# Graph layers over 100,000 nodes: feed-forward results of 40 groups stay in SBUF for the last pass, and two engines issue the setup's weight loads

### What is the reference?

```python
x = x + gat_block(relu(layernorm(x)), edges)
h = relu(layernorm(x))
# second block, on h:
z  = edge_attention(layernorm(h), edges)      # scattered over the nodes, gated
y  = h + z
h2 = layernorm(y) * ln2_g + ln2_b
y2 = y + gelu(h2 @ ffn_w1.T + ffn_b1) @ ffn_w2.T + ffn_b2
g  = mean(y2, axis=0)                         # over all nodes
s  = sigmoid(relu(g @ se_w1.T + se_b1) @ se_w2.T + se_b2)
out = x + y2 * s
```

### What was edited?

Of the 196 groups, the 40 with m from 155 to 194 leave `y2` in a new tile `kept` (128 x 40 x 512 elements, 80 KB in each partition) that lives through the last two passes. For these, `ffn_pass` issues no store, and `squeeze_and_out` issues no load of `y2` and multiplies out of `kept`. The counts of the semaphores are computed per group, so SyncE's and GpSimd's programs in `ffn_pass` and SyncE's in `squeeze_and_out` are now written out in full instead of as loops. In the setup, of the 32 weight loads SyncE issues every third (11, after its edge loads), and ScalarE the other 21, as soon as the same padding is written.

```diff
+KEPT = 40
+def is_kept(m, count):
+    return count - 1 - KEPT <= m < count - 1
+
+def loaded_or_stored(m, count):
+    return sum(1 for x in range(m) if x % SLOTS == m % SLOTS and not is_kept(x, count))
 ...
 def ffn_pass(nc, k):
+        def rows_made(st):
+            return k.kept[:, st.m - (NG - 1 - KEPT)] if is_kept(st.m, NG) else O[:, st.slot]
             def store(st):
+                if is_kept(st.m, NG):
+                    return
                 sp.wait_ge(y2_ready, st.m + 1)
-                if st.last:
-                    sp.wait_ge(y2_out[(st.m - 1) % SLOTS], 16 * ((st.m - 1) // SLOTS + 1))
                 sp.dma_start(k.rows_of(k.y2_t, st), O[:, st.slot]).then_inc(y2_out[st.slot], 16)
-            run_steps(sp, NG, [(0, load), (6, store)])
+            run_steps(sp, NG, [(0, load), (6, store)], loop=False)
 ...
-                rows = O[:, st.slot]
+                rows = rows_made(st)
-            run_steps(pool, NG, [(1, rsqrt2), (0, rsqrt1), (6, add_rows)])
+            run_steps(pool, NG, [(1, rsqrt2), (0, rsqrt1), (6, add_rows)], loop=False)
 ...
-                v.tensor_tensor(O[:, st.slot], Y[:, st.slot], pN[:, :].rearrange("p (j f) -> p j f", j=J), ALU.add).then_inc(y2_ready, 1)
+                v.tensor_tensor(rows_made(st), Y[:, st.slot], pN[:, :].rearrange("p (j f) -> p j f", j=J), ALU.add).then_inc(y2_ready, 1)
 ...
 def squeeze_and_out(nc, k):
                 sp.dma_start(X[:, st.slot], k.rows_of(k.x1_t, st)).then_inc(rows_in[st.slot], 16)
-                sp.dma_start(Y[:, st.slot], k.rows_of(k.y2_t, st)).then_inc(rows_in[st.slot], 16)
-            run_steps(sp, NG, [(0, load)])
+                if not is_kept(st.m, NG):
+                    sp.dma_start(Y[:, st.slot], k.rows_of(k.y2_t, st)).then_inc(rows_in[st.slot], 16)
+            run_steps(sp, NG, [(0, load)], loop=False)
 ...
-                v.tensor_tensor(O[:, s], Y[:, s], k.srow[:, :].unsqueeze(1).to_broadcast([P, J, P]), ALU.mult).then_inc(mults, 1)
+                y2 = k.kept[:, st.m - (NG - 1 - KEPT)] if is_kept(st.m, NG) else Y[:, s]
+                v.tensor_tensor(O[:, s], y2, k.srow[:, :].unsqueeze(1).to_broadcast([P, J, P]), ALU.mult).then_inc(mults, 1)
 ...
 # setup, SyncE:
-                for to, of in loads:
+                for to, of in loads[1::3]:
                     sp.dma_start(to, of, allow_slow_non_contiguous=True).then_inc(loaded, 16)
 # setup, ScalarE:
+                act.wait_ge(pads, 5)
+                for to, of in loads[0::3] + loads[2::3]:
+                    act.dma_start(to, of, allow_slow_non_contiguous=True).then_inc(loaded, 16)
                 act.wait_ge(turned, 1)
```

More of the change, by code:

```diff
@@ L1648, in store @@
             def store(st):
+                if is_kept(st.m, NG):
+                    return
                 sp.wait_ge(y2_ready, st.m + 1)
-                if st.last:
-                    sp.wait_ge(y2_out[(st.m - 1) % SLOTS], 16 * ((st.m - 1) // SLOTS + 1))
                 sp.dma_start(k.rows_of(k.y2_t, st), O[:, st.slot]).then_inc(y2_out[st.slot], 16)
-            run_steps(sp, NG, [(0, load), (6, store)])
+            run_steps(sp, NG, [(0, load), (6, store)], loop=False)
             for s in range(SLOTS):
-                sp.wait_ge(y2_out[s], 16 * ((NG - 1 - s) // SLOTS + 1))
+                sp.wait_ge(y2_out[s], 16 * sum(1 for x in range(s, NG, SLOTS) if not is_kept(x, NG)))
         @block.gpsimd
@@ L1721, in add_ffn @@
                 v.wait_ge(back_done, st.m + 1)
-                need(v, y2_out[st.slot], 16 * st.k)
+                if not is_kept(st.m, NG):
+                    need(v, y2_out[st.slot], 16 * loaded_or_stored(st.m, NG))
                 need(v, sum_done, st.m - 3)
-                v.tensor_tensor(O[:, st.slot], Y[:, st.slot], pN[:, :].rearrange("p (j f) -> p j f", j=J), ALU.add).then_inc(y2_ready, 1)
+                v.tensor_tensor(rows_made(st), Y[:, st.slot], pN[:, :].rearrange("p (j f) -> p j f", j=J), ALU.add).then_inc(y2_ready, 1)
             run_steps(v, NG, [(2, scale), (5, add_ffn), (1, centre), (0, take)], loop=False)
@@ L1864, in gated @@
                 s = st.slot
-                v.wait_ge(rows_in[s], 32 * (st.k + 1))
+                v.wait_ge(rows_in[s], 16 * (st.k + loaded_or_stored(st.m, NG) + (1 if is_kept(st.m, NG) else 2)))
+                y2 = k.kept[:, st.m - (NG - 1 - KEPT)] if is_kept(st.m, NG) else Y[:, s]
                 need(v, rows_out[s], 16 * st.k)
-                v.tensor_tensor(O[:, s], Y[:, s], k.srow[:, :].unsqueeze(1).to_broadcast([P, J, P]), ALU.mult).then_inc(mults, 1)
+                v.tensor_tensor(O[:, s], y2, k.srow[:, :].unsqueeze(1).to_broadcast([P, J, P]), ALU.mult).then_inc(mults, 1)
                 v.wait_ge(mults, st.m + 1)
@@ L2401, in build @@
         edge_attention(nc, k)
-        ffn_pass(nc, k)
-        squeeze_and_out(nc, k)
+        with ExitStack() as tail:
+            k.kept = sb("kept", [P, KEPT, J, P], ctx=tail)
+            ffn_pass(nc, k)
+            squeeze_and_out(nc, k)
 _INS = ["x", "src", "dst", "L0_gnn_W1_l", "L0_gnn_W1_r", "L0_gnn_att1", "L0_gnn_b1", "L0_gnn_W2_l", "L0_gnn_W2_r", "L0_gnn_att2",
```

### What did one profiled run look like?

The page is one execution under the profiler, slowest core; times in us unless marked ns, Lnnn a source line. Parts: engine busy times, 40 slices in busy tenths (PEclk is TensorE's granted clock), DMA queues, the critical chain, the costliest instruction groups (busy, mean ns, idle before and its releaser), DMA issues. The chain is left out here.

```text
span 6230.3 us, 112811 instructions
## 1 busy us (share of the span) xinstructions
PE 5227.2 (84%) x24185; PEld 3418.6 (55%) x24185; DVE 5162.5 (83%) x22411; ACT 3447.8 (55%) x8453; POOL 3345.0 (54%) x3183
## 2 busy tenths in 40 slices
PE   4999979999996999999578888886999999999400
PEld 2555556666664888888456665663444444444200
DVE  5999947777775888888688888877999999999676
ACT  3666656666663333333199999993555555555200
POOL 1222267777772777777567777763444444444100
PEclk8999989999997888888688888898999999999755
DMA  5999967766663444444233333322322323223699
GB/s 204 369 364 364 368 187 219 217 214 213 210 213 104 141 144 141 138 142 141 88 83 90 88 89 86 89 70 84 101 98 99 101 97 101 98 100 101 225 401 392
DMA packets 781599, 1055.02 MB, mean 169 GB/s; under 512 B 230869, under 2 KB 387196, under 8 KB 781260
## 3 DMA queue, kind: packets, MB, share of 16 engines
q1 hardware_dynamic: 670956, 835.86, 39.8%
q0 software_dynamic: 82080, 164.62, 9.5%
q10 hardware_dynamic: 28224, 51.39, 2.2%
HBM read 494.48 MB, written 573.46 MB: 171 GB/s over the span
## 5 line engine op out<-in xcount | busy, mean ns | idle before, releaser
L1745 PE MATMUL f_pH<-f_hT,F1T 128*128 128x512 f32 x1568 | 706.5, 593 | 0.0
L1751 PE MATMUL f_pF<-f_GT,F2T 128*128 128x512 f32 x1568 | 705.3, 592 | 0.0
L1666 POOL TENSOR_TENSOR f_r<-f_vu,half 128x4 f32<-128x4 f32 x196 | 199.3, 1017 | 758.1 <-DVE f_vu L95 758.1
L507 ACT ACTIVATE g_signs<-g_pF,g_FB 128x392 f32<-128x392 f32 x784 | 454.0, 586 | 254.5 <-PE g_pF L469 250.5
L1778 ACT ACTIVATE f_GT<-f_pH,fb 128x512 f32<-128x512 f32 x784 | 539.0, 687 | 100.8 <-PE f_pH L1745 97.7
L225 POOL DMA_INDIRECT e_XX<-tab_x,e_IB x392 | 432.5, 1103 | 160.8 <-issue 132.3
L2293 POOL TENSOR_TENSOR rstd<-vpe,half 128x4 f32<-128x4 f32 x196 | 204.6, 1044 | 564.5 <-DVE vpe L95 564.5
L1270 POOL DMA_INDIRECT tab_z<-e_O,e_OB x392 | 402.0, 1025 | 150.0 <-issue 147.9
L849 POOL DMA_INDIRECT tab_x<-g_O,g_OB x392 | 408.7, 1043 | 136.5 <-issue 132.0
L1783 ACT ACTIVATE f_fT<-f_pF,c_ffn_b 128x512 f32<-128x512 f32 x196 | 134.8, 688 | 627.5 <-PE f_pF L1751 627.5
L225 POOL DMA_INDIRECT g_XS<-tab_xx,g_IB x392 | 402.1, 1026 | 142.7 <-issue 122.1
(11 more groups left out here) (476 smaller groups left out, 16069.8 us busy)
## 6 DMA issues: line engine op xcount, KB each, us to landing
tab_xx<-X SPq DMA_DIRECT2D x196, 512.0 KB, 4.8
tab_st<-g_ST SPq DMA_DIRECT2D x196, 272.0 KB, 3.1
X<-in_x SPq DMA_DIRECT2D x196, 256.0 KB, 4.6
tab_h<-H1N SPq DMA_DIRECT2D x196, 256.0 KB, 4.6
tab_x<-X SPq DMA_DIRECT2D x196, 256.0 KB, 4.8
tab_z<-g_zero SPq DMA_DIRECT2D x98, 512.0 KB
f_X<-tab_x SPq DMA_DIRECT2D x196, 256.0 KB, 2.7
f_Z<-tab_z SPq DMA_DIRECT2D x196, 256.0 KB, 3.0
```

What stands on the lines that cost most here:

```text
L507: act.activation(signs[:, i], pF[0:EP, 0:T], ACT.Sign, bias=FB[:, st.wslot, t, 2 + i:3 + i], scale=-1.0, accum_out=raw[:, st.slot, t, i:i ...
L1745: nc.tensor.matmul(pH[c][:, :], k.F1T[:, c], hT[:, st.slot % 2], start=True, stop=True).then_inc(up_done, 1)
L1751: last = nc.tensor.matmul(pF[:, :], k.F2T[:, c], GT[:, st.slot % 2, c], start=c == 0, stop=c == 3)
```

### What were the times without the change?

| | |
|---|---|
| median of three runs | 6237.34 us |
| profiled execution, its own time | 6232.09 us |
| its span in the trace | 6230.3 us |
| busy: TensorE, VectorE, ScalarE, GpSimd | 84%, 83%, 55%, 54% |
| `squeeze_and_out`, first load issued to the end | 5839.4 to 6230.3 us |
| granted TensorE clock over the span | 0.886 |

### What did the forecast say?

The prediction took TensorE to bound the feed-forward pass, transfers the last pass, and the last weight load the setup's start. It summed 6237.3 - 17 (last pass) - 10 (setup) = 6210 us, between 6198 and 6223 us.

### Did it help?

Faster: a run takes 0.5% less time than it did.

The changed kernel takes 6201.92 us (median of 6 runs, 6190.94 to 6213.56) against 6233.97 us for the kernel before in the same comparison: 32 us less, ratio 0.995 with a 95% interval of 0.9941 to 0.996.

A forecast was written before the change was run, and what follows sets the result against it.

The forecast's parts named there:

- its two terms: Gains summed in the prediction: 17 us in the last pass and 10 us in the setup.
- The setup: 10 us predicted: Setup: sharing out the weight loads starts compute earlier, 10 us, all on the path, as every later stage waits for this.
- the estimate that SyncE's last load would go out near 29 us: Setup: with 11 weight loads left to SyncE, the last goes out near 29 us and lands near 32.
- a longer stay behind the edge loads: Setup: ScalarE's 21 loads share engines with the edge loads and may lengthen SyncE's 6.97 us stall by some us.
- The last pass: 17 us predicted: Last pass: 40 kept groups without their load of y2 take 1.55 us each, a gain of 17 us.
- the suspicion against the ring of 4 buffers: Last pass: with 4 slots a store has about three steps to land, so some of the 20 us was taken off.
- the limit passes to VectorE: Last pass: a kept group's transfers need only 1.31 us, so VectorE bounds it at about 1.45 us.
- VectorE's pair of instructions: Last pass: two VectorE instructions of 692 ns per group, about 1.45 us with the waits between them.
- The feed-forward pass: nothing predicted: Feed-forward pass: dropping 40 stores and writing loops out removes work nobody waits for; no gain counted.
- The rival forecast: Feed-forward pass: written-out programs come late, 0.2 us for each of 196 groups, 39 us, time 6249 us; slower's chance 0.02.

### Why was the prediction right, and where two of its terms were not?

**The main cause.** The kernel became 32 us faster by the medians (6233.97 to 6201.92 us; 29.3 us between the two profiled executions) for three reasons, of which only two were foreseen. The setup starts its compute 7.0 us earlier. The last pass is 10.6 us shorter, since 40 groups no longer load `y2`. And the edge attention, in between and untouched, is 12.2 us shorter, because ScalarE's 21 weight loads are 21 more instructions at the head of its program and move its later loop to a place from which it runs without a stop. This last was shown by moving code alone: 21 empty instructions in the kernel before cut the edge attention from 1168.0 to 1155.7 us and the kernel by 14.0 us, and 107 more in the changed kernel brought that stage back to 1166.1 us and left the kernel at 6211.19 us. All eight profiled kernels fall into two groups by this alone: 1165.3 to 1168.0 us with the 8 stops of 1.2 to 1.3 us on average at the head of the loop in the four whose loop stands at its old place or 128 instructions behind it, 1154.8 to 1155.8 us without the stops in the four where it stands 21 behind. (The lone 1168.0 us is the kernel before; its others stand at 1165.3 to 1166.1 us.)

**The direction and the size.** The prediction said 27 us faster, 6210 us, between 6198 and 6223 us. It was right, but with errors that cancel, and that is luck: its two terms were 9 us too large together, and a term of 12 us was missing. With the missing term taken back by the 107 empty instructions, the kernel took 6211.19 us, 20 us below the 6231.28 us of the kernel before in that comparison, against the 27 us that were summed up. That this lies 1 us from the forecast is a coincidence too, since the sum started from 6237.3 us, which three runs had given, 6 us above the later median. The range would have held even so.

**The setup: 10 us predicted, 7.0 measured.** The mechanism held: all later work waits for the last weight load, and SyncE issued them one after the other. The step that failed was the estimate that SyncE's last load would go out near 29 us and land near 32 us. It went out at 31.2 us, and VectorE started at 36.1 us. SyncE reached its first weight load 2.1 us later than before; from its last issue to the start 4.9 us passed instead of 3.0. The prediction had allowed for a longer stay behind the edge loads, with ScalarE's transfers on the same engines, and got its direction right. No run took this apart. The transfers that SyncE's queue waits behind are slow: each of the three large edge loads moves 194.5 KB over 127 partitions, and where one of them runs alone, from 5 to 12 and from 16 to 24 us of the kernel before, the DMA engines are busy for a share of 0.07 and move 24 to 25 GB/s, a sixteenth of the 400 GB/s of the last pass. That is about one DMA engine's part of the 16, an estimate from this share; why it is no more is not shown.

**The last pass: 17 us predicted, 10.6 measured.** That a kept group would be quicker since its load of `y2` is gone was right, and so was the suspicion against the ring of 4 buffers, but the size was not: a kept group was put at 1.55 us and took 1.69 us, against 1.96 us for a group with its load, where the prediction had counted 1.99 us. The prediction had argued that the limit passes to VectorE, and it did so only in part: the wait that ends last in front of a kept group is the store of the group four before, 11.8 us in all, and VectorE is busy for 47.7 of 60 us there. With 8 buffers for the stores a kept group took 1.57 us, near the forecast, and the waits moved to the loads of `x1`, 7.3 us. So of the 0.36 us above the undisturbed 1.33 us, 0.12 us come from the depth of the stores' ring; most of the rest is the wait for the loads of `x1` (7.3 us over 40 groups are 0.18 us), and whether those are held by their 4 slots or by the transfers themselves is not shown. VectorE's pair of instructions, put at 1.45 us with its waits, takes 1.33 us when nothing holds it.

**The feed-forward pass: nothing predicted, nothing measured.** It took 1580.3 us before and 1581.2 us after. TensorE is busy for 996.5 of 1000 us in both, so the 40 stores that fell away shortened nothing. The rival forecast, that SyncE's and GpSimd's programs written out in full would come late and cost up to 39 us, did not come about (its 0.2 us a group was the author's estimate, which no run shows): with only these loops written out the kernel took 6232.63 us, ratio 1.000 (0.9991 to 1.0009).

**What the prediction did not look at.** It asked what the change does where it acts, and for ScalarE's new loads only whether they get in the way of others. It did not ask what stands behind them in ScalarE's program. The sign was in the trace of the kernel before: in a stage where ScalarE is busy for 1080 of 1168 us, 10.4 us of its idle time ended with "issue" at the first line of its loop body, once a turn.

### What carries over to other kernels?

Add up the stages of two traces before believing a total: here the sum was nearly right, while one stage that nobody had touched held more of the gain than either part that was meant. Where an engine fills its stage and waits once in every turn of a loop, at the first line of the body, for nothing that the profile names, look at the packets of the instruction queue (here 104 with the waits, 66 without), and move the code by a few empty instructions as a test; and when a change that adds or removes instructions is measured, look for such a wait to appear or vanish far behind it, here 3048 us behind the setup. If a load is taken out of a loop, work out how fast the remaining rings of buffers can turn before crediting it the whole difference, as the stores and the other loads keep their old depth.

### What did the runs show of the hardware that was not expected?

- The place of ScalarE's loop in its program changed the time of the edge attention, 1165.3 to 1168.0 us at its old place or 128 instructions behind it and 1154.8 to 1155.8 us at 21 behind it. With the same instructions in the body, ScalarE stops for 1.1 to 1.5 us at the head of its loop after each of the 8 jumps back, or not at all. A shift by 21 instructions makes the difference (1168.0 to 1155.7 us), and at a shift of 128 in all the stops are back (1166.1 us); no place between or beyond was run. With the stops, 104 packets of instructions of 8.2 KB are fetched in 1020 us, without them 66, so 4.8 packets more for each of the 8 jumps.
- The traces tie the stops to the fetching of instructions. The stops stand at the target of the jump back, the additional packets come with them (104 against 66), and both in the kernel before and in that with 107 empty instructions one packet of this queue lies in the last microsecond ahead of each of the 8 stops, as between 3491.16 and 3492.16 us, before the stop that ends at 3493.38 us. That the stop is the wait for this packet is the likely reading, but not shown by itself. The packets in this queue are 8.2 KB, and those of a second instruction queue in the same traces 16.3 KB (46 packets, 0.75 MB).
- ScalarE's other long loop, in the first graph attention pass, showed no such wait in either kernel, with 36 packets from 800 to 1870 us in both. There ScalarE waits for TensorE for 238 us of that stretch at its line 507 (508 after) alone, which could hide short stops, so that it is free of them is not shown.
- The DMA engines were busy for a share of 0.96 and moved 310 GB/s, among the kept groups, and for 1.05 and moved 402 GB/s, in the same pass with one load more per group. Their busy share alone did not tell how much they moved: with deeper stores the share stayed at 0.96 and the rate rose to 333 GB/s.
